# Self attention of a decoder layer: query weights loaded unpadded and spread on chip, and the order of the prologue changed

## The chip, the cores and the metric

The kernel runs on the 8 NeuronCores of one Trainium2 chip. Every core runs the same program on its own 4 of the 32 sequences, and nothing is exchanged between cores. The metric is the device time of one execution in microseconds (us), that of the slowest core. A core has TensorE (PE: matrix products, with a separate track for loading weights), VectorE (DVE), ScalarE (ACT), GpSimd (POOL) and SyncE (SP), which here only issues transfers, and 16 DMA engines that all queues share.

## What is computed

One decoder layer with normalisation after each part, in float32. x is (32, 56, 128), the context (32, 1500, 96).

```python
x = layernorm(x + self_attn(x))          # 16 heads of 8, 4 groups of keys and values, causal
x = layernorm(x + cross_attn(x, ctx))    # 8 heads of 64, 1500 keys of width 96, plus bo
x = layernorm(x + ffn(x))                # 8 experts, the best 2 per row, and a shared one; silu(x Wg) * (x Wu) @ Wd

# self_attn
q = einsum('btc,hdc->bthd', x, Wq); k, v = einsum('btc,gdc->btgd', x, Wk), ...(x, Wv)
scores = einsum('bqhd,bkhd->bhqk', q, repeat(k, 4)) * 8 ** -0.5, causal mask
out = softmax(scores) @ repeat(v, 4);  return out @ Wp.T + bp
# cross_attn
q, k, v = x @ Wq, ctx @ Wk, ctx @ Wv;  return softmax(q k^T * 64 ** -0.5) @ v @ Wo + bo
```

## The kernel before

**Units of work.** A core's four sequences ("batches" n = 0..3) form two pairs (p = 0, 1) of 2 × 56 = 112 rows. Self attention, the normalisations and the experts work on a pair, cross attention on a batch.

**One written order.** The function `schedule` (line 61) writes one list of items by hand. Every engine walks the same list and does its own part of each item; between engines semaphores order the work. So an item's place in the list sets its place in the queue of every engine that has a part in it, and an engine that waits for one item does nothing of the later ones. SyncE walks the list too: `ct`, `v` and `w` items issue the next load into the buffer that they free.

**Items of self attention**, for pair p: `S0k`, `S0q` are the projections of keys with values, and of queries (TensorE), each followed by a copy on ScalarE and a split into a high and a low part on VectorE. `S1` are four products of scores, one for each j, whose row maxima VectorE takes; `S2` turns the maxima; `S3` are four products of scores turned, with the maxima taken off, each followed by an exponential on ScalarE; `S4` multiplies with the values and ScalarE copies the result; `O` turns it and VectorE divides; `S5`, `S6` project, `stats1` and `x1` normalise with a reciprocal root on GpSimd, `S7` turns the rows, `S8` (two halves) makes the queries of cross attention, with a copy on ScalarE. Results in PSUM lie in two lanes of two banks each. `masks` are ScalarE's copies of the identity and of two masks out of the constants `cst`.

**Weights of self attention.** One array `sw` in SBUF holds, for each of 128 rows, 512 columns of query weights, 128 of key weights, 32 of value weights and 3 helper columns. In the query part each group of 32 columns holds the same 8 weights three times and 8 zeros; this padding is made on the host. Two transfers load it from ScalarE's queue: the last 163 columns (81.5 KB), then the query part (256 KB).

**Items of cross attention.** `prod_qk` and `prod_vo` multiply weights with each other in four quarters each; `qk_out` and `vo_out` copy the results. `ct`, `v`, `w` split a piece of the context (twice) and of the experts' weights into high and low parts: the high part on ScalarE, the low part on GpSimd. For each batch 12 `max` items (a product of 500 columns on TensorE in one of two banks, then a reduction on VectorE) find the row maxima; `mrow` turns them into a row that is added to the queries. Then 12 steps of `scores`, each with three products, every second one with two exponentials on ScalarE (`exp`) and a low part on VectorE (`lo`), and 12 `sums`. The maxima of batch n + 1 are spread over the steps of batch n by the table `paces` (line 98), one entry for each step. `fill` items are products of no use on a cleared buffer, 512 columns each; there are 21.

**The start**: TensorE waits for a cleared buffer (`warm`), does eight fills, then `S0k` of pair 0, `S0q`, five fills, and `S1`. Before the changed places: `S0q` of pair 0 waits for its weights at line 463, `S0k` at lines 469 to 473, `S1` for pair 0's splits and for two of the masks.

## Time and profile before

| | us |
|---|---|
| median of 3 runs (155.79 to 158.3) | 156.93 |
| the profiled execution | 157.02 |
| its span, slowest core (7) | 155.2 |
| spans of all cores | 151.6 to 155.2 |
| TensorE, VectorE, ScalarE, GpSimd busy in it | 137.7, 105.8, 90.5, 66.7 |

The span runs from the first to the last instruction of a core; what the time has beyond it lies outside the profile. Times of events below are counted from the start of the core's span. The first transfers are issued at 0.74 (`xt` from SyncE, the last columns of `sw` from ScalarE), 1.16 (the query part of `sw`), 1.20 (`cst`), 1.68 (`wqk`), 2.25 (three of the context) and so on, up to two of `w_all` at 8.12 and after.

A line of a timeline gives start, length, engine, line of the kernel, the operation, what it writes and reads, the shape and the number of instructions merged, and in brackets for how long the engine was idle before and what released it. Lengths of products include their tail, during which the next one already streams, so the step between two starts is what one costs in a row of them. A share of busy time is no measure of what limits: a stage is limited by the wait that ends last in it.

### The profile page before, as it was taken

The numbers are of one execution on the slowest core, as the hardware profiler recorded it, in microseconds if no ns is written. First come the engines' busy times: TensorE is split into PE (matmuls) and PEld (weight loads), VectorE is DVE, ScalarE is ACT, GpSimd is POOL, SyncE is SP. The second block draws the span as 40 slices with busy tenths as digits, with TensorE's granted clock in tenths as the row PEclk, the third lists the DMA queues.
The fourth block names the chain that finished last, engine by engine and source line by source line (L and its number), as shares of the span: only waits on it lengthen the run. The fifth ranks groups of instructions, "written<-read, shape, count | busy, mean of one in ns | idle before, by whom it ended". The sixth has DMA issues, their size and how long they took to land.

```text
span 155.2 us, 2209 instructions; the slowest of 8 cores (151.6 to 155.2 us)
## 1 busy us (share of the span) xinstructions
PE 137.7 (89%) x735; PEld 104.9 (68%) x735; DVE 105.8 (68%) x224; ACT 90.5 (58%) x161; POOL 66.7 (43%) x73
## 2 busy tenths in 40 slices
PE   6499998999797999988989999997999978999960
PEld 2365655763475878866868788886887857868840
DVE  0316516599379893699896989387658597698542
...
GB/s 82 203 241 197 193 144 72 0 0 104 152 175 176 106 87 12 108 43 99 105 151 0 0 0 65 87 0 0 0 0 0 4 0 2 0 2 4 15 0 15
DMA packets 4819, 10.26 MB, mean 66 GB/s; under 512 B 676, under 2 KB 2900, under 8 KB 4808
## 3 DMA queue, kind: packets, MB, share of 16 engines
...
HBM read 10.01 MB, written 0.11 MB: 65 GB/s over the span
## 4 chain that ended last, share of the span: by engine, by line
PE 60%; DVE 23%; DMA 4%; issue 4%; POOL 3%; ACT 3%; POOLq 0%; ACTq 0%; DVEq 0%
DVE mx L924 6%; PE ps_a L616 6%; PE ps_u L652 5%; PE ps_u L654 5%; PE ps_u L653 5%; DVE p_lo L932 4%; DMA sw<-in_s_w 4%; PE ps_b L637 4%; PE ps_b L638 4%; PE ps_b L639 4%; DVE r_ln L947 3%; PE ps_b L695 2%; PE ps_a L670 2%; PE ps_a L672 2%; PE ps_a L671 2%
## 5 line engine op out<-in xcount | busy, mean ns | idle before, releaser
L924 DVE TENSOR_REDUCE mx<-ps_a 112x1 f32<-112x500 f32 x48 | 30.8, 670 | 8.4 <-PE ps_a L616 8.2
L932 DVE TENSOR_TENSOR p_lo<-p_whole,p_hi 125x896 fp32r<-125x896 f32 x24 | 31.0, 1295 | 5.2 <-ACT p_whole L818 5.2
L816 ACT ACTIVATE p_hi<-ps_b 125x896 fp32r<-125x896 f32 x24 | 22.1, 920 | 18.6 <-PE ps_b L639 18.4
L818 ACT ACTIVATE p_whole<-ps_b 125x896 f32<-125x896 f32 x24 | 21.9, 913 | 0.0
L1080 POOL TENSOR_TENSOR ct_lo<-ct_raw,ct_hi 96x500 fp32r<-96x500 f32 x12 | 15.8, 1322 | 9.6 <-ACT ct_hi L720 9.6
L616 PE MATMUL ps_a<-ct_hi,xq_hi 96*112 96x500 f32 x48 | 18.5, 413 | 1.6 <-DVE mx L924 1.4
L652 PE MATMUL ps_u<-p_hi,v_hi 125*97 125x448 f32 x48 | 18.3, 382 | 0.7 <-DVE p_lo L932 0.7
L1086 POOL TENSOR_TENSOR v_lo<-v_raw,v_hi 125x384 fp32r<-125x384 f32 x12 | 13.1, 1096 | 12.4 <-ACT v_hi L720 12.4
L637 PE MATMUL ps_b<-xq_hi,ct_hi 97*125 97x448 f32 x48 | 17.9, 373 | 0.0
L638 PE MATMUL ps_b<-xq_lo,ct_hi 96*125 96x448 f32 x48 | 17.7, 368 | 0.0
L654 PE MATMUL ps_u<-p_hi,v_lo 125*96 125x448 f32 x48 | 17.6, 366 | 0.0
L653 PE MATMUL ps_u<-p_lo,v_hi 125*97 125x448 f32 x48 | 17.5, 365 | 0.0
L639 PE MATMUL ps_b<-xq_hi,ct_lo 96*125 96x448 f32 x48 | 17.5, 365 | 0.0
L1060 POOL TENSOR_TENSOR rstd<-mv,eps 112x1 f32<-112x1 f32 x6 | 3.0, 497 | 32.2 <-DVE mv L902 32.2
L1092 POOL TENSOR_TENSOR gu_lo<-w_raw,gu_hi 128x768 fp32r<-128x768 f32 x6 | 11.2, 1863 | 12.9 <-ACT gu_hi L720 12.8
L831 ACT ACTIVATE p_s<-ps_a 112x256 f32<-112x256 f32 x18 | 6.9, 385 | 12.9 <-PE ps_a L672 12.8
L616 PEld LDWEIGHTS ps_a<-ct_hi,xq_hi 96*112 96x112 f32 x48 | 8.2, 174 | 6.7 <-issue 5.5
L1092 POOL TENSOR_TENSOR wd_hl<-w_raw,wd_hl 128x768 fp32r<-128x768 f32 x3 | 7.8, 2608 | 7.7 <-ACT wd_hl L720 7.7
L695 PE MATMUL ps_b<-wd_hl,v_hi 128*112 128x256 f32 x36 | 10.4, 341 | 0.4 <-DVE v_lo L1018 0.4
L637 PEld LDWEIGHTS ps_b<-xq_hi,ct_hi 97*125 97x125 f32 x48 | 8.9, 186 | 2.7 <-ACT xq_hi L720 0.5
L1013 DVE SCALAR_TENSOR_TENSOR ct_raw<-ps_a,wt,p_s 112x256 f32<-112x256 f32 x16 | 7.7, 482 | 4.2 <-ACT p_s L831 3.9
L638 PEld LDWEIGHTS ps_b<-xq_lo,ct_hi 96*125 96x125 f32 x48 | 9.0, 188 | 1.0
...
## 6 DMA issues: line engine op xcount, KB each, us to landing
...
sw<-in_s_w ACTq DMA_DIRECT2D x1, 256.0 KB, 6.6
cst<-in_consts SPq DMA_DIRECT2D x1, 180.0 KB, 6.8
...
```

The source lines that it names most:

```text
L616: mm(ps_a[k % 2][0:PT, 0:CHUNK], xq_hi[0:CX, n, r * PT:(r + 1) * PT], ct_hi[0:CX, s, chunk * CHUNK:(chunk + 1) * CHUNK], start=True, stop= ...
L637: mm(dst, ct_hi[:, s, keys], xq_hi[:, n, :], start=True, stop=False)
L638: mm(dst, ct_hi[0:CX, s, keys], xq_lo[:, n, :], start=False, stop=False)
L639: ins = mm(dst, ct_lo[:, s, keys], xq_hi[0:CX, n, :], start=False, stop=True)
L652: mm(ps_u[0:CX + 1, 0:XR], v_hi[0:KT, s, t, :], hi, start=(t == 0), stop=False, skip_group_check=True)
L653: mm(ps_u[0:CX + 1, 0:XR], v_hi[0:KT, s, t, :], lo, start=False, stop=False, skip_group_check=True)
L654: ins = mm(ps_u[0:CX, 0:XR], v_lo[0:KT, s, t, :], hi, start=False, stop=(t == NT - 1), skip_group_check=True)
L816: act_f(p_hi[use % 3][0:KT, :, :], src, ACT.Exp, scale=X_SCALE)
L818: act_f(p_raw[use % 2][0:KT, :, :], src, ACT.Exp, scale=X_SCALE).then_inc(exp_raw, 1)
L924: reduce(mx[:, r, chunk:chunk + 1], ps_a[k % 2][0:PT, 0:CHUNK], AX.X, ALU.max).then_inc(a_max, 1)
L932: tt(p_lo[use % 3][0:KT, :, :], p_raw[use % 2][0:KT, :, :], bits(p_hi[use % 3][0:KT, :, :]), ALU.subtract).then_inc(plo_set, 1)
L1092: ptt(lo, w_source(i), bits(hi), ALU.subtract).then_inc(w_pool, 1)
```

## The change

The host no longer pads the query weights: `sw` has 128 + 163 = 291 columns and comes in one transfer (145.5 KB). GpSimd clears an area of 512 columns (in `p_s`, which is free then) right after `warm`, and ScalarE copies the 128 columns three times into it, with a stride; TensorE's `S0q` of pair 0 waits for these copies. `S0k` and `S0q` of pair 1 now come ahead of `S1` of pair 0. Their splits on VectorE become items of their own (`k_low`, `q_low`); pair 1's follow `S2`. `masks` comes in two halves, the first ahead of `S0q`. The products `prod_qk` and `prod_vo`, the `S1` of pair 1 and `w` 0 are moved; fills are 11 instead of 21. Three maxima of batch 1 stand around `mrow` of batch 0 (`ahead = 3`), and `paces[0]` spreads the nine that are left over the steps 2 to 9. At the first maximum of a batch VectorE waits for the `negm` of the batch before.

```diff
-SW_COLS = Q_COLS + SG * 32 + SG * SD + 3
+SW_COLS = C + SG * 32 + SG * SD + 3
...
-    add(("fill", 8, 0), ("S0k", 0), ("S0q", 0), ("masks",), ("fill", 5, 0), ("S1", 0, 0), ("S1", 0, 1), ("fill", 1, 0),
-        ("S1", 0, 2), ("S1", 0, 3), ("ct", 0, 0), ("prod_qk", 0), ("prod_qk", 1), ("qk_out", 0), ("S2", 0), ("ct", 0, 1),
-        ("S0k", 1), ("S3", 0, 0), ("S3", 0, 1), ("prod_qk", 2), ("S3", 0, 2), ("prod_qk", 3), ("S3", 0, 3), ("S0q", 1))
+    add(("fill", 9, 0), ("S0k", 0), ("k_low", 0), ("masks", 0), ("S0q", 0), ("q_low", 0), ("masks", 1), ("S0k", 1),
+        ("S0q", 1), ("S1", 0, 0), ("S1", 0, 1), ("prod_qk", 0), ("S1", 0, 2), ("S1", 0, 3), ("ct", 0, 0), ("prod_qk", 1),
+        ("qk_out", 0), ("S2", 0), ("k_low", 1), ("q_low", 1), ("prod_qk", 2), ("ct", 0, 1))
+    groups("S3", 0, 0, 1, 2, 3)
+    add(("S1", 1, 0))
     groups("S4", 0, 0, 1, 2, 3)
-    add(("qk_out", 1), ("ct", 0, 2), ("fill", 2, 0), ("O", 0), ("S1", 1, 0), ("S5", 0), ("v", 0, 0), ("S6", 0),
-        ("stats1", 0), ("S1", 1, 1), ("prod_vo", 0), ("prod_vo", 1), ("vo_out", 0), ("prod_vo", 2), ("prod_vo", 3),
-        ("x1", 0), ("S7", 0), ("vo_out", 1), ("S1", 1, 2), ("S1", 1, 3), ("S8", 0, 0), ("S2", 1), ("max", 0, 0), ("max", 0, 1),
-        ("S8", 0, 1), ("w", 0))
+    add(("prod_qk", 3), ("qk_out", 1), ("O", 0), ("ct", 0, 2), ("S1", 1, 1), ("S5", 0), ("v", 0, 0), ("S1", 1, 2), ("S6", 0),
+        ("stats1", 0), ("S1", 1, 3), ("w", 0), ("prod_vo", 0), ("prod_vo", 1), ("vo_out", 0), ("x1", 0), ("S2", 1),
+        ("S7", 0), ("S8", 0, 0), ("max", 0, 0), ("max", 0, 1), ("S8", 0, 1))
 
     between = {2: [("S3", 1, 0)], 3: [("S3", 1, 1), ("xq_lo", 0, 0)], 4: [("v", 0, 1), ("S3", 1, 2)],
-               5: [("S3", 1, 3), ("xq_lo", 0, 1)], 6: [("v", 0, 2)], 7: [("S4", 1, 0), ("S4", 1, 1), ("S4", 1, 2), ("S4", 1, 3)],
-               8: [("w", 1)], 9: [("O", 1), ("ct", 1, 0)], 10: [("ct", 1, 1)], 11: [("fill", 2, 2)]}
+               5: [("S3", 1, 3), ("xq_lo", 0, 1)], 6: [("v", 0, 2), ("prod_vo", 2)],
+               7: [("S4", 1, 0), ("S4", 1, 1), ("S4", 1, 2), ("S4", 1, 3)], 8: [("ct", 1, 0), ("prod_vo", 3), ("vo_out", 1)],
+               9: [("O", 1), ("w", 1)], 10: [("ct", 1, 1)], 11: [("max", 1, 0), ("max", 1, 1)]}
...
-    add(("mrow", 0), ("fill", 3, 2))
+    add(("mrow", 0), ("max", 1, 2), ("fill", 2, 2))
...
-    paces = {0: (0, 1, 1, 1, 1, 2, 2, 2, 2), ...
+    ahead = 3
+    paces = {0: (0, 0, 1, 1, 1, 1, 1, 1, 1, 2), ...
...
-                first, count = sum(paces[n][:t]), sum(paces[n][t:t + 1])
+                first, count = sum(paces[n][:t]) + (0 if n else ahead), sum(paces[n][t:t + 1])
...
+        wq_all = p_s[:, :, :].rearrange("p g n -> p (g n)")[:, 0:Q_COLS]
+        wq_pad = wq_all.rearrange("c (j m) -> c j m", j=SJ)
...
-                    pe.wait_ge(sw_ld, 16)
+                    pe.wait_ge(wq_set, 3)
...
-            act.dma_start(sw[:, Q_COLS:], s_w[:, Q_COLS:]).then_inc(swk_ld, 16)
-            act.dma_start(sw[:, 0:Q_COLS], s_w[:, 0:Q_COLS]).then_inc(sw_ld, 16)
+            act.dma_start(sw[:, :], s_w).then_inc(sw_ld, 16)
             act.wait_ge(warm_set, 1)
             act_f(table[:, :], warm[:, 0:1], ACT.Exp)
-            act.wait_ge(swk_ld, 16)
+            act.wait_ge(sw_ld, 16)
+            act.wait_ge(wq_zero, 1)
+            for r in range(3):
+                copy(wq_all.rearrange("c (m d) -> c m d", d=32)[:, :, r * SD:(r + 1) * SD],
+                     sw[:, 0:C].rearrange("c (m d) -> c m d", d=SD)).then_inc(wq_set, 1)
...
+                if k == 0:
+                    wait(dve, negm_set, n)
...
+            fill(wq_all, 0.0).then_inc(wq_zero, 1)
```

## Rows read from the trace of the kernel before

**Rows 1.** Cores view; span and mean granted TensorE clock of a core

```profile
core 6: 151.7 us, clock 0.989
core 7: 155.2 us, clock 0.994
```

**Rows 2.** Waits of core 7, 0 to 42 us: total, times, longest

```profile
PE ps_u L464 <- DMA sw<-in_s_w: 2.2, 1, 2.2
```

**Rows 3.** Transfers of core 7: KB each, us from issue to landing

```profile
sw<-in_s_w ACTq DMA_DIRECT2D x1, 256.0 KB, 6.6
...
cst<-in_consts SPq DMA_DIRECT2D x1, 180.0 KB, 6.8
...
sw<-in_s_w ACTq DMA_DIRECT2D x1, 81.5 KB, 3.0
```

**Rows 4.** Timeline of TensorE, core 7: start us, length us, what

```profile
1.32 3.59 PE L704 MATMUL ps_a<-wd_hl 128*128 128x512 bf16 x8 [1.32 <-POOL wd_hl L1045]
...
7.80 2.05 PE L464 MATMUL ps_u<-xt,sw 128*128 128x112 f32 x8 [2.25 <-DMA sw<-in_s_w]
...
11.78 0.58 PE L482 MATMUL side<-mask_b,ident_b 112*112 112x448 bf16 x1
...
30.23 0.70 PE L616 MATMUL ps_a<-ct_hi,xq_hi 96*112 96x500 f32 x2
...
41.50 0.46 PE L637 MATMUL ps_b<-xq_hi,ct_hi 97*125 97x448 f32 x1
```

**Rows 5.** The same of TensorE, core 6

```profile
4.71 0.56 PE L474 MATMUL side<-xt,sw 128*128 128x112 f32 x2
...
5.37 1.15 PE L464 MATMUL ps_u<-xt,sw 128*128 128x112 f32 x8
...
8.32 0.40 PE L482 MATMUL side<-mask_b,ident_b 112*112 112x448 bf16 x1 [0.72 <-DVE q_s L862]
...
13.08 0.40 PE L501 MATMUL ps_u<-mask_b,ident_b 112*112 112x448 bf16 x1 [0.36 <-DVE q_hm L883]
...
18.87 0.62 PE L524 MATMUL ps_u<-cst,m_pl 128*112 128x128 f32 x4 [0.22 <-ACT m_pl L720]
...
21.70 1.99 PE L606 MATMUL ps_b<-p_whole 64*96 64x128 f32 x16
...
26.60 0.70 PE L616 MATMUL ps_a<-ct_hi,xq_hi 96*112 96x500 f32 x2
...
37.88 0.47 PE L637 MATMUL ps_b<-xq_hi,ct_hi 97*125 97x448 f32 x1
```

**Rows 6.** Timeline of GpSimd, core 7, first clears

```profile
1.76 0.53 POOL L1050 MEMSET m_pl<- 128x512 f32 x1
```

**Rows 7.** Timeline of ScalarE, core 6

```profile
21.22 0.53 ACT L720 ACTIVATE v_hi<-v_raw 125x384 fp32r<-125x384 f32 x1 [0.37 <-DMA v_raw<-in_ctx_n]
```

**Rows 8.** The page's slices of 3.9 us: rate of all transfers

```profile
GB/s 82 203 241 197 193 144 72 0 0 104 152 175 176 106 87 12 108 43 99 105 151 0 0 0 65 87 0 0 0 0 0 4 0 2 0 2 4 15 0 15
```

**Rows 9.** Timeline of VectorE, core 6

```profile
23.58 0.41 DVE L906 TENSOR_SCALAR x_ln<-ps_u,mv,rstd 112x128 f32<-112x128 f32 x1 [0.80 <-POOL rstd L1062]
```

**Rows 10.** Issues of `w_raw` up to 8.5 us, core 7: time to landing

```profile
DMA to landing us min/median/max: 14.5/14.5/14.5
```

**Rows 11.** Timeline of VectorE, core 7

```profile
43.37 0.68 DVE L924 TENSOR_REDUCE mx<-ps_a 112x1 f32<-112x500 f32 x1 [3.16 <-PE ps_a L616]
...
57.13 1.08 DVE L932 TENSOR_TENSOR p_lo<-p_whole,p_hi 125x896 fp32r<-125x896 f32 x1
```

**Rows 12.** Timeline of TensorE, core 7, first scores

```profile
47.90 0.29 PE L541 MATMUL side<-cst,x_ln 112*128 112x112 f32 x1 [0.94 <-DVE x_ln L906]
```

**Rows 13.** Stretches of core 5: busy us of each engine, then granted clock

```profile
5.56:7.29 1.73, 0.00 (x0) 0.00 (x1) 1.08 (x4) 0.36 (x1) 1.67 (x2) 1.00 0.90 226
...
8.86:13.86 5.00, 5.00 (x21) 2.94 (x18) 3.09 (x5) 1.98 (x6) 0.61 (x2) 0.66 1.09 215
```

**Rows 14.** The same for the maxima of batch 0, core 7

```profile
30.23:41.50 11.27, 9.90 (x50) 5.20 (x49) 9.54 (x18) 6.86 (x14) 7.22 (x7) 1.00 0.25 57
```

More of the change, by code:

```diff
@@ L212, in bass_decoder_layer @@
         sw = sb("sw", [128, SW_COLS])
-        wq_pad = sw[:, 0:Q_COLS].rearrange("c (j m) -> c j m", j=SJ)
-        wk_pad = sw[:, Q_COLS:Q_COLS + 128]
-        wv = sw[:, Q_COLS + 128:SW_COLS - 3]
+        wk_pad = sw[:, C:C + 128]
+        wv = sw[:, C + 128:SW_COLS - 3]
         q_part, k_part, k_ones = (sw[:, SW_COLS - 3 + n:SW_COLS - 2 + n] for n in range(3))
@@ L291, in bass_decoder_layer @@
         y_banks = (ps_b[0][0:PT, 1, 0:2 * C], ps_b[1][0:PT, 0, 0:2 * C])
-        xt_ld, sw_ld, swk_ld, cst_ld, wqk_ld, wvo_ld, swp_ld, bias_ld, gw_ld, xn_ld, v_ld = sems(
-            "xt_ld sw_ld swk_ld cst_ld wqk_ld wvo_ld swp_ld bias_ld gw_ld xn_ld v_ld")
+        xt_ld, sw_ld, wq_zero, wq_set, cst_ld, wqk_ld, wvo_ld, swp_ld, bias_ld, gw_ld, xn_ld, v_ld = sems(
+            "xt_ld sw_ld wq_zero wq_set cst_ld wqk_ld wvo_ld swp_ld bias_ld gw_ld xn_ld v_ld")
         ct_ld = [sem(f"ct_ld{c}") for c in range(CHUNKS)]
@@ L472, in S0k @@
                     pe.wait_ge(xt_ld, 16)
-                    pe.wait_ge(swk_ld, 16)
+                    pe.wait_ge(sw_ld, 16)
                 mm(bank[:, 0:PT], wk_pad, x, start=True, stop=True)
@@ L800, in split_w, with masks @@
                     copy(gw_hl[0][:, :], gw[:, :]).then_inc(gw_hi_set, 1)
-            def masks(item):
-                act.wait_ge(cst_ld, 16)
-                copy(ident_b[:, :], ident[:, 0:PT]).then_inc(masks_set, 1)
-                for m in range(2):
-                    copy(mask_b[:, m, :, :], over(cst[0:PT, None, 128 + m * PT:128 + (m + 1) * PT], [PT, SJ, PT]))\
-                        .then_inc(masks_set, 1)
-                copy(ident_r[:, :], ident[0:PT, 0:PT]).then_inc(masks_set, 1)
+            def masks(item, m):
+                if m == 0:
+                    act.wait_ge(cst_ld, 16)
+                    copy(ident_b[:, :], ident[:, 0:PT]).then_inc(masks_set, 1)
+                copy(mask_b[:, m, :, :], over(cst[0:PT, None, 128 + m * PT:128 + (m + 1) * PT], [PT, SJ, PT]))\
+                    .then_inc(masks_set, 1)
+                if m:
+                    copy(ident_r[:, :], ident[0:PT, 0:PT]).then_inc(masks_set, 1)
             def exp(item, n, u):
@@ L858, in free, with q_low @@
                 return lane_free[turn(item)[0]]
-            def S0q(item, p):
+            def q_low(item, p):
+                item = ("S0q", p)
                 dve.wait_ge(q_hi_set, p + 1)
@@ L863, in S0q, with k_low @@
                     .then_inc(free(item), 1)
-            def S0k(item, p):
+            def k_low(item, p):
+                item = ("S0k", p)
                 bank = bank_of(item)
@@ L1030, in put @@
                 normalized(norm(("out", p)), p, xn[:, p, :], r_ln[p][:, :], out_set)
-            stages = {"S0q": S0q, "S0k": S0k, "S1": S1, "S2": S2, "O": O, "S6": S6, "stats1": stats1, "x1": x1,
+            stages = {"q_low": q_low, "k_low": k_low, "S1": S1, "S2": S2, "O": O, "S6": S6, "stats1": stats1, "x1": x1,
                       "xq_lo": rest_of_queries, "max": maxima, "lo": probs_lo, "Y": Y, "stats2": stats2,
@@ L1035, in _ @@
                       "split": split_hid, "out": last, "put": put}
-            dve.wait_ge(swk_ld, 16)
+            dve.wait_ge(sw_ld, 16)
             dve.wait_ge(filled, FILLS)
@@ L1120, in self_weights @@
 def self_weights(wq, wk, wv):
-    q = np.zeros((C, SJ, SG, 32), np.float32)
+    q = wq.reshape(SG, SJ, SD, C).transpose(3, 1, 0, 2)
     k = np.zeros((C, SG, 32), np.float32)
-    heads = wq.reshape(SG, SJ, SD, C).transpose(3, 1, 0, 2)
     keys = wk.transpose(2, 0, 1)
     for r in range(3):
-        q[:, :, :, r * SD:(r + 1) * SD] = heads
         k[:, :, r * SD:(r + 1) * SD] = keys
```

2 lines of the change are left out of this document (1 added, 1 removed).

## The prediction

> **What bounds the kernel now.** I read four views: the span of each core, the waits of the first 42 us, the transfers, and the order of instructions on TensorE of a late core (7) beside an early one (6). The cores don't end together: core 7 needs 155.2 us, core 6 151.7 [rows 1]. The waits name the cause: on core 7 the query projection waits 2.2 us for `sw`, the padded query weights [rows 2]; that transfer of 256 KB lands 6.6 us after its issue, the 81.5 KB of keys and values beside it 3.0 us after [rows 3]. Core 7 reaches its first score product (`S1`) at 11.78 and the first cross-attention scores at 41.50; core 6, which does not wait, at 8.32 and 37.88 [rows 4, 5]. From there to the end they take 155.2 − 41.50 = 113.7 and 151.7 − 37.88 = 113.8. So the whole difference between cores is made ahead of `S1`, and a change there has to be read on both: what it gives core 7 counts until core 7 is no later than the rest. From the first scores on TensorE runs nearly without a gap.
>
> **Loads and the spreading.** The change issues one transfer of 291 columns × 128 rows × 4 B = 145.5 KB in place of 81.5 + 256: 192 KB less. Bounds for its landing: 3.0 us (the smaller row) and 6.6 us (the larger) after 0.74; by size, 3.0 + 64/256 of the 4.0 us that the larger, issued 0.4 later, lands behind the smaller gives 4.0, so `sw` is there at about 4.7. The Trainium skill ("DMA: Bandwidth & Descriptors", the anatomy of one DMA) gives some 2.0 us plus the bytes at 436 GB/s; by that the old 256 KB would have landed after about 2.6 us and nothing would be left to gain. The trace has 6.6 [rows 3], so the measurement decides.
>
> POOL now first zeroes 128×512 f32, 0.53 us by the like clear of `m_pl` [rows 6], ahead of its twelve fills, which then end near 4.2. ScalarE copies 128 elements per partition three times after the landing; the nearest row is `v_hi`, 384 elements in 0.53 [rows 7], so 0.5 (as much data in one) to 1.6 (three such); I take 0.7, as each has a third: weights ready at 5.4. Nine warming products instead of eight: (4.71 − 1.32)/8 = 0.42 each [rows 4, 5], so keys start at 5.13, queries 0.66 later (4.71 to 5.37, [rows 5]) at 5.8. Landing, clearing and copies thus hide behind the warming products: cost nothing; if `sw` landed at 6.6 + 0.74 they would cost 1.9.
>
> Pair 1's projections now stand between: 1.9 for pair 0's queries (2.05 with the tail on core 7, [rows 4]; these first products run at half speed, as the same group at 5.37 on core 6 takes 1.15, [rows 5]), then for pair 1 about 0.4 + 1.0 at the high clock or 0.66 + 1.9 at the low. `S1` starts at 9.1 to 10.3; VectorE's split of pair 0 allows 9.1. I take 9.3: 2.5 earlier than core 7, but 1.0 later than core 6.
>
> `masks` is now ahead of the query copy on ScalarE and waits for `cst`, which lands at 1.2 + 6.8 = 8.0 [rows 3]. Queries are done at 7.7; with 192 KB less in flight, at the 203 to 241 GB/s of that stretch [rows 8] up to 0.9 us, it lands near 7.1: nothing, at worst 0.7.
>
> **Pair 0 up to the first maximum.** `S1` to `S3` takes 4.76 on core 6 (8.32 to 13.08); one of two quarters of `prod_qk` leaves its path, of whose 0.5 half was on it: 4.5, `S3` at 13.8. `S3` to `O` is 5.79 there (13.08 to 18.87); two quarters of such products (four of `prod_vo` take 1.99, so 0.5 each, 0.6 with the switch) and pair 1's queries, 1.0, leave it. ScalarE's exponentials then end last, and pair 1's first `S1` product has to be fed by VectorE's moved split, so of 2.2 I count 1.4: `O` at 18.2. The bounds are 0 and 2.2. On core 6 that would be 0.7 earlier than now, but the next link doesn't follow: ScalarE waits for `v_raw` until 21.22 [rows 7], POOL's `v_lo` follows and stands ahead of the reciprocal root, and the normalised rows come at 23.58 [rows 9]. With 192 KB less ahead `v_raw` lands 0 to 0.9 earlier; I take 0.8, rows at 22.8. From there to the first maximum it is 3.02 now (to 26.60, [rows 5]); two `S1` products of pair 1 leave that stretch, 0.25: first maximum at 25.6, against 30.23 on core 7 [rows 4]. `w` is moved ahead of this; its load, issued at 8.12, lands 14.5 later [rows 10], so 22.6, or 21.8 with less in flight, and ScalarE is free again by 23.3: just hidden, at worst 0.8.
>
> **Maxima and scores.** From first maximum to scores is 11.28 now (26.60 to 37.88). VectorE limits it, its work stays, but two quarters of `prod_vo`, 0.5 each, now stand between maxima on TensorE: most of it fits in waits for banks, I count 0.3, bounds 0 and 1.0. Three of batch 1's maxima fill a VectorE gap of 3.16 us [rows 11], so cost nothing there; on TensorE they replace warming products. Scores start at 37.2.
>
> In batch 0's scores three maxima go; two take 0.70 with the tail [rows 5], so about 0.23 each, 0.7 in all, of TensorE. Before step 5 that is lost again: TensorE already idles 0.94 for pair 1's normalised rows [rows 12], which depend on POOL, and idles longer. After it, batch 1's last two maxima move to step 9, where VectorE still has the low parts of queries and of probabilities (1.08) in front and then two reductions of 0.68 [rows 11]; the product that turns the maxima into a row then waits some 1.0. Net I take +0.3, bounds −0.7 and +0.7. The moved wait on `negm` costs nothing: the value is made by the same engine just before.
>
> Sum: 37.2 + 113.8 + 0.3 = 151.3; the last of eight cores 0.2 later, 151.5. The profiled execution takes 157.02 for a span of 155.2, 1.8 outside: **153.3** if the clock stays up. This execution is 0.1 above the median of 156.93, so I use it unchanged.
>
> **The clock** speaks against this. Ten of the 21 warming products go. On core 5 TensorE did nothing for 1.73 us, from 5.56 to 7.29, and then worked; its granted clock was 1.00 until 8.86, then fell to 0.50: the mean over the next 5 us is 0.66, so the low level (1.2 GHz) lasted 3.4 [rows 13]. In the new order TensorE has from about 22 to 25.6 only the products of `S2`, `S7` and `S8`, and by the walk above idles between them about 1.8 us in several pieces, since pair 1's `S1` and two quarters of `prod_vo` no longer lie there. A fall would reach the maxima. That stage has TensorE busy 9.90 of 11.27 us [rows 14]; five warming products (1.3) leave it, two quarters of `prod_vo` and three maxima, without tails as much or a little more, come. Between 8.6 and 9.9 us of work at half speed take 17.2 to 19.8, so 5.9 to 8.5 more, or 0.34 to 0.43 per us of low clock: one spell of 3.4 us costs 1.2 to 1.5. Part of it will lie ahead of the maxima, so I take 1.0. The Trainium skill ("TensorE: Matmul & The Clock Gate", on the HAM clock gate) says the default state is throttled and activity releases the throttle; core 5 agrees. That at least one core falls I hold likeliest, since all eight have to stay up and the last counts: **154.3**, own range 153.5 to 155.3.
>
> **Rivals.** (1) Clock stays up: 153.3 (152.5 to 154). For it: the idle pieces are each shorter than core 5's one, and `v_raw` may come early enough to close them. (2) A new wait replaces the old one: `sw`, `cst` or `w` lands at its upper bound, or the late row of maxima costs its 1.0 in full: 1.1 on top of the forecast, 155.4. (3) The change doesn't do what it says: the slowest core is slow because its transfers are, and `v_raw` or `w` is as late on it as `sw` was; the 4.6 us at the first maximum shrink to below 1: 156.4. (4) Slower than before: the clock falls near 25 and stays low through all maxima of batch 0: 5.9 to 8.5 on 153.3, so 159.2 to 161.8. It decides once the low level lasts over (156.9 − 153.3)/0.34 = 10.6 us; against it, core 5 rose again after 3.4 us of full work.
>
> **Numbers.** Chances: forecast 0.41, (1) 0.27, (2) 0.14, (3) 0.11, (4) 0.07. I predict 154.3. From 152.6 to 156.8 lie all but (4), part of (3) and the low edge of (1). A measurement of this kernel tells 2% from no change; that is 153.8 below and 160.1 above. Below 153.8 lie four fifths of (1), a third of the forecast: 0.36. Above 160.1 lies two thirds of (4): 0.05. Between them 0.59.
>
> **What would show it.** No wait of TensorE on `sw`; cores within 1.5 us of each other; `S1` at 9.3, `S3` at 13.8, `O` at 18.2, first maximum at 25.6, scores at 37.2; ScalarE still waiting for `v_raw` near 20.4; a stretch at 0.50 after 25 on some cores and none on the early ones; the row of batch 1's maxima waiting on VectorE. Wrong it would be if `S1` came after 10.5, if scores started after 39, or if the distance from scores to the end left 113.1 to 114.5.

## The result, and the profile after

The changed kernel takes 160.94 us in the median of 6 runs (159.92 to 162.53), the kernel before 157.00 (155.79 to 158.3, 6 runs): ratio 1.0225, 95% interval 1.0176 to 1.0274. It is slower, and 4.1 us above 156.8, the upper end of the range given. The ratios leave out executions over 1.5% longer than the fastest of their kernel, or with one die's cores slower than the other's, so they differ a little from the quotients of the medians. Its profiled execution takes 159.92, 1.8 us more than its span of 158.1, as before; so what follows reads the spans. The view of the cores (the columns are those of [rows 1]):

```profile
core 0: 156.7 us, clock 0.976
core 1: 153.9 us, clock 0.986
core 2: 154.6 us, clock 0.973
core 3: 157.7 us, clock 0.951
core 4: 157.3 us, clock 0.955
core 5: 157.0 us, clock 0.955
core 6: 158.1 us, clock 0.949
core 7: 152.6 us, clock 0.977
```

Core 6, before among the first to end, is the last now. The gap between late and early cores, 3.6 us before, has not closed; it is 5.5 us. And the granted clock is down on every core, most on the slowest. The stretches of core 6 show where (columns as in [rows 13]; the last four fields are POOL's busy time, the granted clock, the share of DMA engines, GB/s):

```profile
18.30:22.00 3.70, 3.32 (x21) 2.33 (x21) 2.61 (x8) 1.36 (x4) 1.24 (x1) 1.00 0.64 160
22.00:27.33 5.33, 2.37 (x17) 1.54 (x15) 1.24 (x3) 2.57 (x6) 3.98 (x6) 0.88 0.27 83
27.33:34.00 6.67, 6.67 (x23) 5.04 (x23) 4.27 (x7) 2.64 (x6) 0.61 (x1) 0.59 0.15 53
34.00:40.00 6.00, 5.05 (x28) 2.60 (x27) 5.04 (x11) 3.69 (x7) 4.04 (x4) 0.97 0.17 47
40.00:47.00 7.00, 7.00 (x23) 5.62 (x24) 2.34 (x5) 3.39 (x6) 3.30 (x3) 0.53 0.58 155
47.00:50.00 3.00, 2.31 (x11) 1.49 (x9) 2.81 (x6) 2.75 (x4) 2.31 (x3) 1.00 0.45 131
```

TensorE has 2.37 us of work in the 5.33 us ahead of the first maximum (27.33). Its clock is at the lower of its two levels (1.2 GHz) from 26.0 to 32.9 and again from 39.7 to 46.5. The chain of waits of core 6 in that stretch (start, length, what) says what TensorE had to wait for:

```profile
6.57 15.22 DMA v_raw<-in_ctx_n
...
22.42 0.93 POOL v_lo L1099
23.35 0.16 POOL rstd L1073
...
24.17 0.42 DVE x_ln L916
...
24.72 0.30 PE side L545
...
25.46 1.26 PE ps_u L554 x8
...
27.33 1.17 PE ps_a L620 x2
```

It begins at the issue of `v_raw`, 15.22 us before its landing; then ScalarE's `v_hi`, POOL's `v_lo`, which stands ahead of the reciprocal root, the normalised rows, and only then `S7`, `S8` and the first maximum. On TensorE (timeline as in [rows 4]) that is an idle time of 1.77, and two shorter ones behind it:

```profile
22.35 0.60 PE L497 MATMUL ps_b<-cst,m_pl 112*128 112x112 f32 x4
24.72 0.29 PE L545 MATMUL side<-cst,x_ln 112*128 112x112 f32 x1 [1.77 <-DVE x_ln L916]
25.46 1.24 PE L554 MATMUL ps_u<-x1t,qk_prod 128*96 128x112 f32 x8 [0.45 <-ACT x1t L724]
27.33 1.17 PE L620 MATMUL ps_a<-ct_hi,xq_hi 96*112 96x500 f32 x2 [0.63 <-ACT xq_hi L724]
```

Milestones, in us from the start of the core's span:

| | forecast | after, core 6 | before, core 6 | before, core 7 |
|---|---|---|---|---|
| first `S1` | 9.3 | 8.70 | 8.32 | 11.78 |
| first `S3` | 13.8 | 13.73 | 13.08 | |
| `O` | 18.2 | 18.29 | 18.87 | |
| normalised rows | 22.8 | 24.17 | 23.58 | |
| first maximum | 25.6 | 27.33 | 26.60 | 30.23 |
| first scores | 37.2 | 42.09 | 37.88 | 41.50 |
| scores to end | 114.1 | 116.0 | 113.8 | 113.7 |

Up to `O` the walk held, in part by luck: `S1` came 0.6 early, and the way from there to `S3` took 5.03, 0.5 more than the 4.5 forecast. Behind `O` three things went wrong: rows 1.4 late, maxima 14.76 long where I had 11.6, and 1.9 lost after the scores.

The wait for `v_raw` is not core 6's alone. Before, one core of eight waited for it, 0.37 us [rows 7]; now seven do. From each core's timelines and its granted clock:

| core | ScalarE waits for `v_raw` | TensorE idle ahead of `S7` | first stretch at 0.50 |
|---|---|---|---|
| 4 | 3.01 | 3.23 | 10.2 |
| 0 | 2.65 | 2.88 | 6.8 |
| 5 | 1.91 | 2.14 | 6.8 |
| 3 | 1.56 | 1.78 | 6.8 |
| 6 | 1.54 | 1.77 | 6.8 |
| 1 | 0.88 | 1.11 | 3.4 |
| 2 | 0.57 | 0.80 | none |
| 7 | none | 0.33 | 3.4 |

A longer stop goes with a longer low stretch, but core 7 fell at 26.0 behind stops of only 0.33, 0.44 and 0.63 us, and core 2 stayed up behind longer ones. Another low stretch begins at 37.0 on core 2 and at 39.7 to 40.5 on cores 3, 5 and 6, around the row of maxima, where warming products are gone.

### The profile page after: what moved, and what is told of

Its sections match the earlier page's. It is cut to its first block, busy times and chain, and to the rows that moved or that the text cites. A ratio compares the mean times of both kernels' runs of the same rounds, so it can differ in the third digit from the quotient of the medians.

```text
span 158.1 us, 2195 instructions; the slowest of 8 cores (152.6 to 158.1 us)
## 1 busy us (share of the span) xinstructions
PE 138.6 (88%) x725; PEld 106.9 (68%) x725; DVE 106.2 (67%) x224; ACT 91.9 (58%) x164; POOL 69.2 (44%) x74
## 4 chain that ended last, share of the span: by engine, by line
PE 53%; DVE 23%; DMA 10%; issue 4%; POOL 3%; SPq 3%; ACT 2%; POOLq 0%; DVEq 0%
DMA v_raw<-in_ctx_n 10%; PE ps_a L620 7%; DVE mx L936 6%; DVE p_lo L944 5%; PE ps_u L656 5%; PE ps_u L657 4%; PE ps_u L658 4%; PE ps_b L641 4%; PE ps_b L642 4%; PE ps_b L643 4%; DVE r_ln L959 3%; PE ps_b L699 2%; PE ps_a L674 2%; PE ps_a L676 2%; PE side L554 2%
## 5 line engine op out<-in xcount | busy, mean ns | idle before, releaser
L936 DVE TENSOR_REDUCE mx<-ps_a 112x1 f32<-112x500 f32 x48 | 31.4, 672 | 11.9 <-PE ps_a L620 11.7
L620 PE MATMUL ps_a<-ct_hi,xq_hi 96*112 96x500 f32 x48 | 20.7, 453 | 3.0 <-DVE mx L936 2.3
L641 PE MATMUL ps_b<-xq_hi,ct_hi 97*125 97x448 f32 x48 | 18.8, 391 | 0.0
L1093 POOL TENSOR_TENSOR ct_lo<-ct_raw,ct_hi 96x500 fp32r<-96x500 f32 x12 | 16.8, 1399 | 4.5 <-ACT ct_hi L724 4.5
L642 PE MATMUL ps_b<-xq_lo,ct_hi 96*125 96x448 f32 x48 | 18.3, 381 | 0.0
L643 PE MATMUL ps_b<-xq_hi,ct_lo 96*125 96x448 f32 x48 | 18.2, 378 | 0.0
L1073 POOL TENSOR_TENSOR rstd<-mv,eps 112x1 f32<-112x1 f32 x6 | 3.2, 540 | 32.9 <-DVE mv L912 32.9
L1105 POOL TENSOR_TENSOR gu_lo<-w_raw,gu_hi 128x768 fp32r<-128x768 f32 x6 | 11.9, 1991 | 8.3 <-ACT gu_hi L724 8.3
L620 PEld LDWEIGHTS ps_a<-ct_hi,xq_hi 96*112 96x112 f32 x48 | 9.2, 194 | 7.5 <-issue 5.5
L641 PEld LDWEIGHTS ps_b<-xq_hi,ct_hi 97*125 97x125 f32 x48 | 9.4, 196 | 2.2 <-ACT xq_hi L724 0.3
## 6 DMA issues: line engine op xcount, KB each, us to landing
sw<-in_s_w ACTq DMA_DIRECT2D x1, 145.5 KB, 2.9
```

What stands on the lines that cost most here:

```text
L620: mm(ps_a[k % 2][0:PT, 0:CHUNK], xq_hi[0:CX, n, r * PT:(r + 1) * PT], ct_hi[0:CX, s, chunk * CHUNK:(chunk + 1) * CHUNK], start=True, stop= ...
L641: mm(dst, ct_hi[:, s, keys], xq_hi[:, n, :], start=True, stop=False)
L642: mm(dst, ct_hi[0:CX, s, keys], xq_lo[:, n, :], start=False, stop=False)
L643: ins = mm(dst, ct_lo[:, s, keys], xq_hi[0:CX, n, :], start=False, stop=True)
L936: reduce(mx[:, r, chunk:chunk + 1], ps_a[k % 2][0:PT, 0:CHUNK], AX.X, ALU.max).then_inc(a_max, 1)
L1105: ptt(lo, w_source(i), bits(hi), ALU.subtract).then_inc(w_pool, 1)
```

## The experiments

My theory after the result: **the loss is TensorE's clock, which falls twice; once in the thin stretch ahead of the first maximum (wait for `v_raw` and `w_raw`, pair 1's products and warming products gone), once at the row.** A fall is a drop of the granted clock from 1.00 to 0.50. The rivals were that the waits and the new order cost by themselves, or that one fall brings the other about. Each ratio is to the kernel before, from runs on the same chip, with its 95% interval; falls, spans and times of events are those of the profiled execution. The diffs are cut down to the places that change, `...` standing for the rest. The "Gram" products or stage of some expectations are `S8`.

**Warming products in the wait.** Nine are added: six ahead of `S7`, one ahead of `S8`, two ahead of the first maximum.

```diff
-        ("S7", 0), ("S8", 0, 0), ("max", 0, 0), ...
+        ("fill", 6, 0), ("S7", 0), ("fill", 1, 0), ("S8", 0, 0), ("fill", 2, 0), ("max", 0, 0), ...
```

> The changed kernel with nine warming products more: six ahead of S7, one ahead of S8 (first half), two ahead of the first maximum, all where TensorE idles. Clock theory (the loss of the changed kernel is its stretches of 3.4 to 6.8 us at 0.50 from 26 us on, brought by the idle time ahead of S7): no stretch at 0.50 in the maxima, first maximum to scores back from 12.3 to 14.8 us to 11.3 to 12, ratio to the kernel before 0.97 to 0.985. Order theory (prod_vo and batch 1's maxima in the stage of maxima cost by themselves): clock stays up but the stage still takes over 12.5 us, ratio 1.00 to 1.02.

Measured: 157.7 us, ratio 1.005 (1.0007 to 1.0094). The fall ahead of the maxima is gone on all eight cores (core 3 fell once before them, from 11.1 to 21.3 us), the one at the row is there on seven (3.4 to 6.8 us long), and on those the distance from scores to end is up to 116.1. More than half of the loss is back by work that computes nothing; and the second fall does not need the first. The ratio lies in the range of the order theory, not in that of the clock theory, which had left out the second fall. On core 1, the one without a fall, the maxima still take 12.17, over the 12 of the clock theory: a part of the loss is not the clock.

**The two splits behind the first products of `S8`.** ScalarE and POOL then don't stand in the wait for loads while the normalised rows need them.

```diff
-        ... ("S5", 0), ("v", 0, 0), ("S1", 1, 2), ... ("S1", 1, 3), ("w", 0), ("prod_vo", 0), ...
-        ("S7", 0), ("S8", 0, 0), ("max", 0, 0), ("max", 0, 1), ("S8", 0, 1))
+        ... ("S5", 0), ("S1", 1, 2), ... ("S1", 1, 3), ("prod_vo", 0), ...
+        ("S7", 0), ("S8", 0, 0), ("v", 0, 0), ("max", 0, 0), ("max", 0, 1), ("S8", 0, 1), ("w", 0))
```

> The changed kernel with the first split of the context rows (v 0) moved from behind S5 to behind the first half of S8, and the first split of expert weights (w 0) behind the second half of S8, as before the change. Wait theory (ScalarE and GpSimd wait there for v_raw at 20 to 23 us and for w at 23, and S7 behind them; the idle time of TensorE is this wait): normalised rows of pair 0 at 22.6 to 22.9 instead of 22.4 to 25.4, the same on all cores; TensorE idles under 1 us ahead of S7; first maximum at 25.3; ratio 0.98 to 1.00 as the clock falls on few cores. Rival (the chain of normalisation is long by itself): rows at over 23.5 and as much low clock as in the changed kernel, ratio 1.01 to 1.03.

Measured: 156.09 us, ratio 0.997 (0.9929 to 1.0011). Normalised rows at 21.7 to 22.8 on all cores, first maximum at 24.6 to 25.7. The first fall is left on cores 3 and 6 (3.4 each), the second on six cores. Scores start at 37.05 to 38.7, and the end is 114.05 later on the two cores without the second fall, up to 116 on the others.

**The load and its spreading alone,** put into the kernel before, whose order stays. (The spread weights lie in a buffer that is written again before pair 1's queries are projected, so those queries are computed from other numbers here; the work is the same.)

```diff
-            act.dma_start(sw[:, Q_COLS:], s_w[:, Q_COLS:]).then_inc(swk_ld, 16)
-            act.dma_start(sw[:, 0:Q_COLS], s_w[:, 0:Q_COLS]).then_inc(sw_ld, 16)
+            act.dma_start(sw[:, :], s_w).then_inc(sw_ld, 16)
+            fill(wq_all, 0.0).then_inc(wq_zero, 1)
+            for r in range(3): copy(...).then_inc(wq_set, 1)
```

> The kernel before with the unpadded query weights, one transfer and the spreading on chip alone; the order of the list, all 21 warming products and the maxima as before. Load theory (the wait for the padded weights is what sets the late cores): all cores reach S1 at 8.3 to 9 and the first scores at 37.9 to 38.8, spans 151.5 to 152.8, ratio 0.975 to 0.985. Rival (late cores are late in all transfers): a core still ends over 154 through its wait on v_raw, ratio 0.99 to 1.00.

Measured: 156.18 us, ratio 0.9916 (0.9861 to 0.997). `S1` at 7.8 to 8.7 on every core, six cores end at 151.3 to 151.7; two fell once for 3.4 us and end at 153.7 and 153.8. Over its timed runs the median core takes 151.9 against 152.8 before. So the load does what it should: it closes the difference between cores at `S1`. But the ratio lies in the rival's range, and the rival is partly right: now four cores wait for `v_raw`, 0.27 to 1.49 us, and the two that wait longest (1.24 and 1.49) are the two that fell. So an earlier start alone already brings ScalarE to `v_raw` too soon; the new order adds to that, from 0.9916 to 1.0225.

**The old maxima, in the changed kernel:** no maxima of batch 1 ahead, the paces of before, and the five warming products at the row as before.

```diff
-               ... 11: [("max", 1, 0), ("max", 1, 1)]}
+               ... 11: [("fill", 2, 2)]}
-    add(("mrow", 0), ("max", 1, 2), ("fill", 2, 2))
-    ahead = 3
+    add(("mrow", 0), ("fill", 3, 2))
+    ahead = 0
```

> The changed kernel with the maxima of batch 1 and the warming products around the row of maxima as before the change (none of batch 1 ahead, fills 2 and 3). Clock theory: the first fall near 26 is as in the changed kernel, the second near 40 goes on most cores, ratio 1.00 to 1.015. Order theory of the three maxima (they delay the row and cost 1 to 2 us): the stage from last maximum to scores shortens by over 1 us at either clock and the distance from scores to the end goes back to 113.8 on all cores, ratio 1.00 to 1.01. If neither matters: 1.02 as the changed kernel.

Measured: 158.61 us, ratio 1.0111 (1.0074 to 1.0148). The first fall comes on all eight cores (3.4 to 10.2 us), a second on two; from scores to end it is 113.8 again on the others. About half of the loss, then, was at the row; this run changes maxima and warming products together, and the sixth experiment tells them apart.

**Both together,** the edits of the second and of the fourth experiment:

```diff
+        ("S7", 0), ("S8", 0, 0), ("v", 0, 0), ("max", 0, 0), ("max", 0, 1), ("S8", 0, 1), ("w", 0))
+               ... 11: [("fill", 2, 2)]}
+    add(("mrow", 0), ("fill", 3, 2))
+    ahead = 0
```

> The changed kernel with both undone together: the two splits that wait for loads (`v_raw`, `w_raw`) stand behind the first products of the Gram stage, and the maxima of batch 1, the paces and the warming products at the row are those of the kernel before. Theory A (the loss is two falls of the granted clock, the first begun in the wait for `v_raw` and `w_raw`, the second at the row of maxima where the warming products are gone): neither fall comes, or one of 3.4 us on a core or two; scores start at 37.0 to 37.8, the end is 113.8 later, spans 151 to 152 on the cores without a fall; ratio to the kernel before 0.97 to 0.985. Rival B (one cause carries both; the fall in the wait brings the other about, and what is undone at the row is worth nothing once the first is gone): as with the splits moved alone, ratio 0.995 to 1.0. Rival C (the stage of maxima itself is longer with a quarter of `prod_vo` between maxima, whatever the clock): first maximum to scores stays 0.8 to 1.2 over the 11.28 of before, on cores with no fall too.

Measured: 155.62 us, ratio 0.9926 (0.9893 to 0.9958). The distance from scores to end is 113.8 on all cores. Five cores don't fall and end at 150.8 to 151.3, three fall once near 25 and end at 152.4 to 153.9, and the last of eight sets the time. So the row's fall is a cause of its own, against rival B: the second experiment had it on five cores that had no first fall, and with it undone the ratio goes from 0.997 to 0.9926 (the intervals overlap; what decides is 113.8 on every core in place of up to 116). The first fall is rarer, not gone, which is where theory A said too much. On the cores without a fall the maxima take 12.0 where before they took 11.28, so rival C is right beside A: +0.8, not my 0.3.

**The splits moved, the new maxima kept, four warming products more around the row.**

```diff
-               ... 10: [("ct", 1, 1)], 11: [("max", 1, 0), ("max", 1, 1)]}
+               ... 10: [("ct", 1, 1), ("fill", 1, 2)], 11: [("fill", 2, 2), ("max", 1, 0), ("max", 1, 1)]}
-    add(("mrow", 0), ("max", 1, 2), ("fill", 2, 2))
+    add(("mrow", 0), ("fill", 1, 2), ("max", 1, 2), ("fill", 2, 2))
```

> The changed kernel with the splits of `v_raw` and `w_raw` moved behind the first Gram products, the three maxima of batch 1 kept where the change put them, and four more warming products around the row of batch 0's maxima. Theory A (the second fall comes of TensorE's idle time around the row, which warming products had filled): no fall at 36 to 40 on most cores, distance from scores to end 114.05 as on the cores without a fall, ratio 0.975 to 0.985. Rival B (it is the three maxima's new place, by their waits for banks or by VectorE being late, not the missing products): the second fall stays on four cores or more, distance from scores to end 115 to 116, ratio 0.995 to 1.005.

Measured: 155.84 us, ratio 0.9936 (0.9903 to 0.997), which is neither theory's figure. What tells them apart does: no core falls at 36 to 40, and scores to end is 114.00 to 114.03 on all eight. So the second fall comes of missing work at the row, and the three maxima's new place costs 0.2 to 0.25. Four cores fell once near 25 and end at 152.7 to 153.6, the others at 151.6; that is why the ratio is not lower.

**The second half of `prod_vo` out of the maxima,** on top of both together: it stands ahead of `x1` again, and pair 1's `S2` behind the first products of `S8`.

```diff
-        ... ("vo_out", 0), ("x1", 0), ("S2", 1),
-        ("S7", 0), ("S8", 0, 0), ("v", 0, 0), ...
+        ... ("vo_out", 0), ("prod_vo", 2), ("prod_vo", 3), ("x1", 0),
+        ("S7", 0), ("vo_out", 1), ("S8", 0, 0), ("S2", 1), ("v", 0, 0), ...
-               ... 6: [("v", 0, 2), ("prod_vo", 2)], ... 8: [("ct", 1, 0), ("prod_vo", 3), ("vo_out", 1)],
+               ... 6: [("v", 0, 2)], ... 8: [("ct", 1, 0)],
```

> As the kernel with the splits moved and the old maxima, and besides, the second half of `prod_vo` and its copy out go back ahead of `x1` and `S8`, out of the stage of maxima. If the products between the maxima cost time there: first maximum to scores goes back to 11.0 to 11.3, and TensorE idles less ahead of `S7`; scores 0.3 to 0.8 earlier than with the old maxima alone. If they fit in waits for banks: the same start of scores within 0.2, since what leaves the stage is paid ahead of the first maximum. Either way, with no fall, ratio 0.965 to 0.98.

Measured: 153.92 us, ratio 0.9755 (0.9699 to 0.9811). It beats both kernels. First maximum at 24.6 to 25.5, about as without the edit, and scores 11.25 to 11.28 later. VectorE's timeline of core 5, with `prod_vo` among the maxima and then without (first line of each the pair that is fed in time):

```profile
30.77 1.25 DVE L936 TENSOR_REDUCE mx<-ps_a 112x1 f32<-112x500 f32 x2
32.59 0.68 DVE L936 TENSOR_REDUCE mx<-ps_a 112x1 f32<-112x500 f32 x1 [0.57 <-PE ps_a L620]
33.61 0.68 DVE L936 TENSOR_REDUCE mx<-ps_a 112x1 f32<-112x500 f32 x1 [0.34 <-PE ps_a L620]
```

```profile
30.80 1.25 DVE L936 TENSOR_REDUCE mx<-ps_a 112x1 f32<-112x500 f32 x2
32.29 1.26 DVE L936 TENSOR_REDUCE mx<-ps_a 112x1 f32<-112x500 f32 x2 [0.24 <-PE ps_a L620]
```

VectorE waits 0.91 us for TensorE in the first and 0.24 in the second. Ahead of `S7` the same products cost nothing, as TensorE waits there for the rows: its idle times up to the first maximum shrink from 0.33, 0.45 and 0.63 to 0.17, 0.44 and 0.24. The first fall is gone on all eight; core 7 fell once near 43.7, behind an idle time of 0.9 for pair 1's rows (span 152.1, the others 149.7 to 150.7); the others have the same idle time and did not fall. Nor is this kernel safe from longer falls: in four of its ten timed runs, which took 155.2 to 156.6 us, one core ended at 153.4 to 154.8 with a mean clock of 0.955 to 0.965, below the 0.980 of core 7 here. By the medians of all runs it takes 0.980 of the kernel before.

**Ten warming products fewer, in the kernel before,** and nothing else changed.

```diff
-    add(("fill", 8, 0), ("S0k", 0), ("S0q", 0), ("masks",), ("fill", 5, 0), ("S1", 0, 0), ("S1", 0, 1), ("fill", 1, 0), ...
+    add(("fill", 9, 0), ("S0k", 0), ("S0q", 0), ("masks",), ("S1", 0, 0), ("S1", 0, 1), ...
-    add(("qk_out", 1), ("ct", 0, 2), ("fill", 2, 0), ("O", 0), ...
+    add(("qk_out", 1), ("ct", 0, 2), ("O", 0), ...
-               ... 10: [("ct", 1, 1)], 11: [("fill", 2, 2)]}
+               ... 10: [("ct", 1, 1)]}
-    add(("mrow", 0), ("fill", 3, 2))
+    add(("mrow", 0), ("fill", 2, 2))
```

> The kernel before with ten of its 21 warming products taken away (nine ahead of the first projection and two at the row of maxima are left, as in the changed kernel) and nothing else. Theory A (the products that went are what lets the clock fall, wherever TensorE then waits): the clock falls on most cores, once ahead of 12 us in the wait for `sw` and again near the row; ratio 1.01 to 1.03. Rival B (the fall in the changed kernel comes of its new wait for `v_raw`, which this one has not): only one or two cores fall, as before; ratio 0.995 to 1.005.

Measured: 167.32 us, ratio 1.0631 (1.0507 to 1.0754), where I had given 1.01 to 1.03. TensorE of core 5 (span 161.8) and the stretches:

```profile
6.86 1.15 PE L464 MATMUL ps_u<-xt,sw 128*128 128x112 f32 x8 [1.41 <-DMA sw<-in_s_w]
9.38 0.59 PE L482 MATMUL side<-mask_b,ident_b 112*112 112x448 bf16 x1 [1.38 <-DVE q_s L862]
```

```profile
4.00:8.00 4.00, 2.59 (x16) 1.73 (x14) 1.50 (x5) 0.36 (x1) 3.44 (x4) 1.00 0.97 221
8.00:12.00 4.00, 2.62 (x9) 1.41 (x8) 1.94 (x3) 2.47 (x6) 0.00 (x0) 0.52 1.14 248
12.00:16.00 4.00, 4.00 (x19) 3.26 (x17) 1.52 (x3) 1.00 (x2) 1.78 (x3) 0.50 0.99 203
16.00:20.00 4.00, 3.95 (x13) 2.38 (x12) 1.86 (x6) 1.45 (x3) 1.52 (x2) 0.50 0.74 190
20.00:24.00 4.00, 4.00 (x19) 3.42 (x22) 0.00 (x0) 1.18 (x3) 0.00 (x0) 0.50 0.24 93
24.00:28.00 4.00, 2.75 (x15) 0.81 (x9) 1.76 (x4) 1.96 (x5) 0.98 (x1) 0.85 0.00 0
```

A stop of 1.41 for `sw`, and one of 1.38 for VectorE's queries, where five of the warming products had been; from 8.2 on the clock is at 0.50 for 17.1 us, although TensorE is busy 3.95 to 4.00 of every 4 us from 12 to 24. The slowest core is another one, core 2 (span 163.9), and its mean clock of 0.990 misleads: the clock row of a profile reads 1.00 up to the first change that it holds, and only the lengths of the products show the level there. The eight products of pair 1's queries, on core 2 and then on core 1, which was at the high level:

```profile
23.26 1.88 PE L464 MATMUL ps_b<-xt,sw 128*128 128x112 f32 x8
15.94 1.04 PE L464 MATMUL ps_b<-xt,sw 128*128 128x112 f32 x8
```

On core 2 products run at half speed from the first to about 37 us: there the clock did not fall, it never rose. In the kernel before, the ten products are worth 10 us. The changed kernel lacks ten too, but it has no wait for `sw`, it has pair 1's projections where those five were, and no core of it fell before 22 us; that these are the reason is argued, no run tried it.

**The changed order untouched, warming products at both places** (those of the first experiment and of the sixth):

```diff
+        ("fill", 6, 0), ("S7", 0), ("fill", 1, 0), ("S8", 0, 0), ("fill", 2, 0), ("max", 0, 0), ...
+               ... 10: [("ct", 1, 1), ("fill", 1, 2)], 11: [("fill", 2, 2), ("max", 1, 0), ("max", 1, 1)]}
+    add(("mrow", 0), ("fill", 1, 2), ("max", 1, 2), ("fill", 2, 2))
```

> The changed kernel with its order and its wait for `v_raw` as they are, and nothing but warming products added: nine in the waits ahead of the first maxima and four around the row. Theory A (most of the loss is the clock): neither fall comes on most cores; the normalised rows still come at 23.2, first maximum at 26.0 to 26.8, scores 12.1 later at 38.1 to 38.9, the end 114.05 later: spans 152.2 to 153.0, ratio to the kernel before 0.980 to 0.990. Rival B (the wait for `v_raw` costs by itself, and products that fill it only delay what waits behind them): no better than with fills in the wait alone, ratio 1.0 or above.

Measured: 155.76 us, ratio 0.9944 (0.99 to 0.9988). The clock falls on no core, and the milestones are those of theory A on all cores but 4: first maximum at 26.0 to 26.8 (27.5 on core 4), scores to end 114.0 to 114.1, spans 152.2 to 153.0 (153.7). Core 5, the changed kernel and then this one:

```profile
22.00:27.00 5.00, 1.94 (x14) 1.35 (x13) 1.06 (x3) 2.54 (x6) 3.98 (x6) 0.98 0.20 72
27.00:34.00 7.00, 6.74 (x22) 5.27 (x23) 3.95 (x7) 2.79 (x6) 0.68 (x1) 0.53 0.21 59
...
40.00:47.00 7.00, 6.59 (x27) 4.98 (x27) 3.61 (x10) 3.44 (x6) 3.61 (x4) 0.76 0.55 158
```

```profile
22.00:26.44 4.44, 3.81 (x22) 2.04 (x22) 0.94 (x2) 2.23 (x5) 3.79 (x6) 1.00 0.26 68
26.44:34.00 7.56, 7.30 (x41) 4.55 (x41) 6.37 (x11) 4.13 (x9) 1.86 (x2) 1.00 0.18 53
...
38.60:47.00 8.40, 7.43 (x36) 5.82 (x35) 6.25 (x11) 7.30 (x12) 5.94 (x7) 1.00 0.52 147
```

157.0 against 152.7 us for that core, with waits for `v_raw` of 1.91 and 1.24; ahead of the first maximum TensorE has 3.81 of 4.44 us to do where it had 1.94 of 5.00. The ratio is 0.004 above theory A's range: the last of eight cores (4) waits 2.48 us for `v_raw`, and warming products don't shorten that. Over the timed runs the median core takes 152.6 and the slowest 154.0. This is what the wait and the longer maxima cost by themselves, and it leaves 0.6% of a gain from the load.

**`v_raw` issued ahead of `wvo`,** in the changed kernel.

```diff
-            sp.dma_start(wvo_f, x_wvo).then_inc(wvo_ld, 16)
             load_v(0)
+            sp.dma_start(wvo_f, x_wvo).then_inc(wvo_ld, 16)
```

> The changed kernel with one transfer moved: `v_raw` is issued ahead of `wvo` instead of behind it. Its 562 KB then have 448 KB less ahead of them, 2.2 at the 203 to 241 GB/s of that stretch. Theory A (`v_raw` behind the other loads is what makes ScalarE late, and TensorE's idle time before `S7` follows from it): `v_hi` starts at 19.8 or earlier, the normalised rows at 22.3, the first fall is gone on most cores, ratio 1.00 to 1.01, as with old maxima or fills in the wait. Rival B (the load that follows takes over: `wvo` now lands at 20 or later and `prod_vo` waits for it, or `w_raw` is as late as before and ScalarE waits there): rows at 22.9 to 23.5 and the fall stays, ratio 1.02.

Measured: 160.5 us, ratio 1.0216 (1.0125 to 1.0308): rival B. Core 2, ScalarE and then TensorE:

```profile
21.37 0.52 ACT L724 ACTIVATE v_hi<-v_raw 125x384 fp32r<-125x384 f32 x1 [1.27 <-DMA v_raw<-in_ctx_n]
23.72 0.85 ACT L724 ACTIVATE gu_hi<-w_raw 128x768 fp32r<-128x768 f32 x1 [1.83 <-DMA w_raw<-in_w_all]
```

```profile
22.76 1.11 PE L610 MATMUL ps_b<-p_whole 64*96 64x128 f32 x8 [1.73 <-DMA p_whole<-in_x_wvo]
```

It waits 1.27 for `v_raw`, 1.83 for `w_raw`, and TensorE now 1.73 for `wvo`: on this core the order of issue changed who waits, and not whether. Seven cores fell, also cores 3 and 5, where ScalarE no longer waits for `v_raw`. This run holds a second finding. On its core 5 the rows come at 22.57, as with both edits together (22.52). TensorE's work is the same instruction for instruction up to `S8`, at 23.86 and 23.81, with idle times of 0.33 and 0.44 or 0.45 in it. Yet the clock fell here (at 24.1) and not there (columns as above). One difference lies at the start: the eight products of pair 0's queries took 1.73 us here and 1.12 there, so the clock rose later here; whether that decides is not shown.

```profile
22.00:26.00 4.00, 2.51 (x14) 1.80 (x13) 1.08 (x3) 1.54 (x5) 2.88 (x4) 0.77 0.30 62
26.00:30.00 4.00, 3.98 (x14) 3.26 (x15) 1.94 (x3) 0.65 (x2) 0.00 (x0) 0.50 0.20 79
```

```profile
22.00:26.00 4.00, 2.47 (x17) 1.82 (x17) 1.09 (x4) 1.81 (x4) 1.08 (x3) 1.00 0.17 53
26.00:30.00 4.00, 3.74 (x22) 2.60 (x20) 3.96 (x7) 3.07 (x7) 2.50 (x2) 1.00 0.00 0
```

**The load alone, own buffer, and the split of `v_raw` behind the first `S8`,** in the kernel before with all its 21 warming products. The load's lines are those shown above; then:

```diff
+        wq_all = sb("wq_all", [128, Q_COLS])[:, :]
-        ... ("S5", 0), ("v", 0, 0), ("S6", 0), ... ("S8", 0, 0), ("S2", 1), ("max", 0, 0), ...
+        ... ("S5", 0), ("S6", 0), ... ("S8", 0, 0), ("S2", 1), ("v", 0, 0), ("max", 0, 0), ...
```

> The kernel before with the load and the spreading of the change (in a buffer of their own) and the split of `v_raw` moved behind the first Gram product; its order is otherwise its own, pair 1's projections, its maxima and its 21 warming products. Theory A (the gain of the change is the load; the new order of the first 20 us brings nothing that the move of one split doesn't): `S1` at 7.9 to 8.7, normalised rows at 22.3 to 22.8, scores at 36.7 to 37.3, spans 150.5 to 151.1, ratio 0.97 to 0.98, as good as the best of the new order. Rival B (the new order shortens the way to the first maximum by itself): normalised rows 0.5 to 1.0 later than in the new order, ratio 0.98 to 0.99.

Measured: 153.53 us, ratio 0.982 (0.9753 to 0.9886). No core falls in the profile, spans 150.8 to 151.7. Normalised rows come at 22.7 to 23.6, against 21.7 to 22.6 in the best kernel: the new order is worth something, as rival B has it. Over the timed runs the median core takes 151.3 here, 150.5 in the best kernel; the intervals of the two ratios overlap, and by the medians of all runs both kernels take 0.980 of the kernel before, so by the time of the slowest core that gain isn't shown.

**Pair 1's `S7` one step later,** in the best kernel.

```diff
-             ... (0, 5): [("S7", 1)],
+             ... (0, 6): [("S7", 1)],
```

> The best kernel so far (splits moved, old maxima, `prod_vo` out of the maxima) with pair 1's `S7` one step later in batch 0's scores, so that TensorE doesn't stop for pair 1's normalised rows there. Theory A (that stop of 0.9 lets the clock fall at 43.5 on one core): no fall on any core, distance from scores to end 113.3 to 113.8, ratio 0.965 to 0.973. Rival B (what then is late is `S8` of pair 1 and the stop only moves): the same distance and the same ratio as the kernel it is made from, 0.970 to 0.981.

Measured: 154.0 us, ratio 0.9833 (0.9781 to 0.9884): no gain. One core fell, as in the kernel it is made from, and on cores without a fall the distance from scores to end is 113.8 to 114.0, not shorter. VectorE's maxima, not the rows, then stop TensorE there (0.38 and 0.68 us on that core).

## Why the prediction was wrong

**Right:** the load. `sw` lands 2.9 after 0.74 on core 6 and 2.8 to 4.3 on all (I had 4.0), the three copies take 0.71 (0.7), the clear 0.53, TensorE waits for none of them, and `S1` starts at 7.8 to 9.0 in every kernel with it, against 8.3 to 11.8 before. `S3` and `O` came within 0.1, the first by two errors that cancel. The late place of the maxima's row costs 0.2 to 0.25 with the clock up (0.3). That `v_raw` would still be waited for I had said.

**The step that failed is the clock.** I named both its causes, the ten products gone and a stretch with idle pieces, and then priced it at 1.0: one spell of 3.4 us on one core. All eight fell, the slowest twice, for 6.8 us each. TensorE's idle time ahead of the maxima, on which I based it, was 3.0 us on that core (2.37 busy of 5.33), not 1.8. The stage of maxima took 14.76 on core 6 where it takes 12.15 with the clock up, 2.6 more, and scores to end 1.9 more: 4.5 us in place of 1.0. The price per us was about right: between first maximum and scores core 6 has 8.0 us at 0.50, 5.6 of the first fall and 2.4 of the second, and 2.6 for these is 0.33; cores 0, 1, 4 and 7, with one fall in that stage, give 0.36 to 0.43, against my 0.34 to 0.43. What failed is the number of spells, their length, and that I looked for one only ahead of the maxima, not at the row, where I had written that the maxima replace warming products. The row to go by was [rows 13], and I read it as reassurance: one core rose again after 3.4 us. The kernel before with ten products fewer has 17.1 us at 0.50 on one core, with TensorE full from 12 us on. Two of my signs of being wrong showed: scores after 39 (42.09) and a distance to the end outside 113.1 to 114.5 (116.0).

**`v_raw`.** I took it to land 0.8 earlier on core 6 and so to leave 22.8 for the rows. It came at 21.82, 0.6 later. Before, its landing shows on core 6 alone [rows 7]; on the others ScalarE came to it later. I used this one value as if it were every core's; in the changed kernel the landings are spread, to 23.1 on core 4. This is +1.4, and it is the mechanism of my rival 3, that other transfers are as late as `sw` was, with 0.11.

**`prod_vo` between maxima** was 0.3 and is 0.8, near its upper bound of 1.0. I counted TensorE's time in its waits for banks; but VectorE sets that stage, and a quarter among the maxima puts off the products that it then waits for.

Together on core 6: 1.4 (rows) + 0.3 (rows to first maximum, where the clock began to fall) + 0.6 (stage, with its fillers) + 2.6 + 1.9 = 6.8 over the 151.3 of the sum: 158.1, the span measured. Of my cases, rival 4 gave 159.2 to 161.8 and holds the result, at a chance of 0.07. That the number fits is in part luck, as its mechanism is half right: the clock fell near 25 on seven cores but rose again inside the maxima, and a second fall did the rest. Its own threshold, over 10.6 us at the low level, was passed: 13.7 us on core 6.

The Trainium skill ("TensorE: Matmul & The Clock Gate", HAM oscillation) describes a kernel that waits for a transfer before each tile and so starts each tile cold. The table by core agrees in direction, with its longest low stretch (10.2) behind its longest stop (3.23). The same page (What's actually happening) says that the watch on activity runs freely and does not start anew with a kernel; the two alike cores with and without a fall fit that, and no run here shows it by itself.

**What stays open.** Which core falls isn't settled by TensorE's timeline of the microseconds before: cores with the same instructions to within 0.06 us from 17 us on did and didn't. The best kernel still fell on one core near 43.7 in its profile. Whether the new order gains on the slowest core over the load with one split moved (0.9755 against 0.982) would need more runs than these. No run took the wait for `v_raw` away from the changed order and left all else: moving the splits also changes what ScalarE and GpSimd do among the maxima.
